# Demodulation rows spread by DMA instead of by matmul, x loads paced by group, projections between the transposes

## What was changed

The demodulation rows (64 rows of 256) are kept in a spare corner of `hid_max`, stored to DRAM once, and from group 1 on loaded into `demod_b` with a broadcast over the 64 tokens of each sequence, by two transfers on ScalarE's queue, issued a step ahead of use. The matmuls and copies that did this go (group 0 keeps them). The two halves of `y` now lie in two banks, so the second half no longer waits for the multiplication of the first. The x loads are issued group by group between the other transfers. In `transpose_xq`, three projection matmuls go between the two halves, and four instead of five come behind.

```diff
+        demod_s = hid_max[0:BATCHES, C:2 * C]
+        demod_rows = nc.dram_tensor("demod_rows", (BATCHES, C), F32, kind="Internal").ap()
...
+            def load_x(g):
+
+                n, p = num(g), g[1] % 2
+                wait_past(sp, ld_x[p], 16 * half_of(g))
+                sp.dma_start(xs[:, bass.ds(n * TT * C, TT * C)].rearrange("p (t c) -> p t c", t=TT),
+                             x[bass.ds(n * GT, GT), :].rearrange("(t p) c -> p t c", p=P)).then_inc(ld_x[p], 16)
...
+            sp.wait_ge(demod_kept, 1)
+            sp.dma_start(demod_rows, demod_s).then_inc(rows_stored, 16)
             load_xt((0, 2))
             load_xt((0, 3))
 
             sp.wait_ge(u_ready, 8)
-            for g in range(GROUPS):
-                sp.dma_start(xs_t[:, g, :].rearrange("p (t c) -> p t c", t=TT),
-                             x[g * GT:(g + 1) * GT, :].rearrange("(t p) c -> p t c", p=P))\
-                  .then_inc(ld_x if g else ld_x0, 16)
+            load_x((0, 0))
+            load_x((0, 1))
             with sp.Fori(0, GROUPS // 2 - 2) as j:
                 for s in range(2):
                     load_xt((j, s + 4))
+                    load_x((j, s + 2))
                     store((j, s))
...
-            def take_demod(g, u):
-
-                n = num(g)
-                act.wait_ge(demod_psum, 2 * n + u + 1)
-                wait_past(act, y_scaled, 2 * n)
...
-                nc.scalar.activation(demod_b[:, u, :], src[:, :], ACT.Copy).then_inc(demod_ready, 1)
+            def take_first_demod(u):
+
+                act.wait_ge(demod_psum, u + 1)
+                act.wait_ge(bias_split, 1)
+                nc.scalar.activation(demod_b[:, u, :], (hbank[1] if u else gbank[0])[:, :], ACT.Copy)\
+                  .then_inc(demod_ready, 1)
+
+            def load_demod(g):
+
+                n = num(g)
+                act.wait_ge(y_scaled, 2 * n)
+                if isinstance(n, int) and n == 1:
+                    act.wait_ge(rows_stored, 16)
+                rows = demod_rows[bass.ds(n * GB, GB), :].rearrange("(t b) c -> b t c", b=2)
+                for h in range(2):
+                    act.dma_start(demod_b[h * SEQ:(h + 1) * SEQ, :, :].rearrange("p u (h c) -> p (u h) c", h=2),
+                                  rows[h:h + 1, :, :].broadcast_to([SEQ, TT, C])).then_inc(ld_demod, 16)
...
                 if a is not None:
                     high_xq(a)
+                if a2 is not None:
+                    load_demod(a2)
...
+            nc.vector.tensor_copy(demod_s, demod_b[0:BATCHES, 0, C:2 * C]).then_inc(demod_kept, 1)
...
             def modulated(g, u):
 
                 n = num(g)
-                pe.wait_ge(sel_ready, n + 1)
                 if u == 0:
+                    pe.wait_ge(sel_ready, n + 1)
+                    pe.wait_ge(xm_ready, CK * n + CK)
                     wait_past(pe, xq_lo_ready, 2 * n)
+                else:
                     wait_past(pe, hq_rounded, TT * (n - 1))
-                else:
-                    pe.wait_ge(demod_ready, 2 * n + 1)
                 for h in range(2):
                     t = 2 * u + h
-                    pick = sel[:, t * P:(t + 1) * P]
-                    mm = nc.tensor.matmul(gbank[0][:, h * C:(h + 1) * C], pick, demod_parts[:, :],
-                                          start=True, stop=True)
-                mm.then_inc(demod_psum, 1)
-                pe.wait_ge(xm_ready, CK * n + CK)
-
-                if u == 1:
-                    pe.wait_ge(y_scaled, 2 * n + 1)
-                for h in range(2):
-                    t = 2 * u + h
-                    pick = sel[:, t * P:(t + 1) * P]
-                    o = gbank[1][:, h * C:(h + 1) * C]
+                    o = gbank[1 - u][:, h * C:(h + 1) * C]
...
-            def transpose_xq(g):
+            def transpose_xq(g, between):
...
                     else:
                         pe.wait_ge(y_scaled, 2 * n + 2)
                         wait_past(pe, z_split, n - 1)
+                        between()
...
-                    pe.wait_ge(y_scaled if u else demod_ready, 2 * (n + 2) + 2)
+                    pe.wait_ge(y_scaled, 2 * (n + 2) + (1 if u else 2))
...
-                    transpose_xq(a)
+                    transpose_xq(a, lambda: fill(3))
...
-                fill(5 if a is not None else 4)
+                fill(4)
```

More of the change, by code:

```diff
@@ L168, in adaln_ffn_program @@
         ld_ln = sem("ld_ln")
+        demod_kept = sem("demod_kept")
+        rows_stored = sem("rows_stored")
+        ld_demod = sem("ld_demod")
         ld_xt = [sem(f"ld_xt{n}") for n in range(2)]
-        ld_x0 = sem("ld_x0")
-        ld_x = sem("ld_x")
+        ld_x = [sem(f"ld_x{n}") for n in range(2)]
         stored = sem("stored")
@@ L347, in _ @@
                     load_xt((j, s + 4))
+                    load_x((j, s + 2))
                     store((j, s))
-            for n in range(GROUPS - 4, GROUPS - 1):
-                store((0, n))
+            for n in range(GROUPS - 2, GROUPS):
+                load_x((0, n))
+                store((0, n - 2))
+            store((0, GROUPS - 2))
             store((0, GROUPS - 1), 0, 2)
@@ L548, in silu @@
                 nc.scalar.activation(hid[:, :, c], cv[:, c % 4, :], ACT.Silu).then_inc(silu_done, 1)
-            def take_demod(g, u):
-                n = num(g)
-                act.wait_ge(demod_psum, 2 * n + u + 1)
-                wait_past(act, y_scaled, 2 * n)
-                if isinstance(n, int) and n == 0:
-                    act.wait_ge(bias_split, 1)
-                src = hbank[1] if isinstance(n, int) and n == 0 and u == 1 else gbank[0]
-                nc.scalar.activation(demod_b[:, u, :], src[:, :], ACT.Copy).then_inc(demod_ready, 1)
+            def take_first_demod(u):
[4 more added lines that the diff above has]
+            def load_demod(g):
+                n = num(g)
+                act.wait_ge(y_scaled, 2 * n)
[5 more added lines that the diff above has]
+                                  rows[h:h + 1, :, :].broadcast_to([SEQ, TT, C])).then_inc(ld_demod, 16)
             def gelu_chunk(g, c):
@@ L638, in step @@
             def step(j, s):
-                _, a, b, d, e = stages(j, s)
+                a2, a, b, d, e = stages(j, s)
                 setup = s if isinstance(j, int) else None
@@ L645, in step @@
                         load_table(ACT.Silu)
-                if a is not None:
-                    take_demod(a, 0)
+                if setup == -1:
+                    take_first_demod(0)
+                    take_first_demod(1)
                 for c in range(4, HC):
-                    if c == 5 and a is not None:
-                        take_demod(a, 1)
                     if b is not None:
@@ L829, in demodulate @@
                 dve.wait_ge(y_psum, 2 * n + u + 1)
-                dve.wait_ge(demod_ready, 2 * n + u + 1)
+                if isinstance(n, int) and n == 0:
+                    dve.wait_ge(demod_ready, u + 1)
+                else:
+                    dve.wait_ge(ld_demod, 32 * n)
                 wait_past(dve, xqt_psum, 2 * n)
@@ L837, in demodulate @@
                 else:
-                    nc.vector.tensor_tensor(y[:, 2 * u:2 * u + 2, :].rearrange("p t c -> p (t c)"), gbank[1][:, :],
+                    nc.vector.tensor_tensor(y[:, 2 * u:2 * u + 2, :].rearrange("p t c -> p (t c)"), gbank[1 - u][:, :],
                                             demod_b[:, u, :], ALU.mult).then_inc(y_scaled, 1)
@@ L942, in residual @@
                 dve.wait_ge(h_scale, 6 * n + 6)
-                if isinstance(n, int) and n == 0:
-                    dve.wait_ge(ld_x0, 16)
-                else:
-                    dve.wait_ge(ld_x, 16 * (GROUPS - 1))
+                dve.wait_ge(ld_x[g[1] % 2], 16 * (half_of(g) + 1))
                 for t in range(2 * u, 2 * u + 2):
@@ L1235, in modulated @@
                                          stop=False)
-                    mm = nc.tensor.matmul(o, pick, bias_parts[:, :], start=False, stop=True)
+                    mm = nc.tensor.matmul(o, sel[:, t * P:(t + 1) * P], bias_parts[:, :], start=False, stop=True)
                 mm.then_inc(y_psum, 1)
-            def transpose_xq(g):
+            def transpose_xq(g, between):
                 n = num(g)
@@ L1247, in transpose_xq @@
                     if k == 0:
-                        pe.wait_ge(demod_ready, 2 * n + 2)
+                        pe.wait_ge(y_scaled, 2 * n + 2)
                         wait_past(pe, x1t_ready, 2 * (n - 1))
```

## The computation

```python
def L0(x, w):                                # modulated linear layer
    styles = w @ (affine_w * gain).T + affine_b
    ws = weight[None, :, :] * styles[:, None, :]
    dcoefs = rsqrt(sum(ws * ws, axis=2) + 1e-08)       # one row of 256 per sequence
    y = einsum('blc,oc->blo', x * styles[:, None, :], weight)
    y = clip(y * dcoefs[:, None, :] + bias, -256, 256)
    # then a quantised feed-forward of width 1024 with a depthwise convolution and silu
    h = silu(conv1d(bit_linear(y, w1)))
    return bit_linear(h, w2)

def L1(x, mu):                               # low-rank linear layer per sequence
    U = (mu @ W_dec + b_dec).reshape(B, 257, 30)
    param = einsum('bik,kj->bij', U, V)
    z = einsum('bsd,bde->bse', x, param[:, :-1]) + param[:, -1][:, None, :]
    h = layernorm(gelu(z @ absmean(W_fc).T), ln_w, ln_b)
    return h @ absmean(W_proj).T

x = x + L0(x, cond)
x = x + L1(x, cond)
```

## Where the time went without the edit

| | before |
|---|---|
| median of three runs | 392.49 us |
| the profiled execution: time, span | 392.56 us, 390.8 us |
| TensorE busy over the span | 353.3 us (90%) |
| VectorE busy | 309.3 us (79%) |
| ScalarE busy | 278.2 us (71%) |
| GpSimd busy | 172.1 us (44%) |
| stretch 200 to 240 us: TensorE, VectorE, ScalarE busy | 38.26, 34.53, 32.04 us, granted clock 1.00 |
| ScalarE copies of demodulation rows (L558), 15 from one bank | 587 ns each |

### Its profile

How to read it: one execution, slowest core, us unless ns; L and a number is a source line. 1 busy time by engine, 2 the same in 40 slices (tenths; PEclk the granted TensorE clock), 3 DMA queues, 4 the chain that set the end, 5 groups by cost and what they waited for, 6 DMA issues and landing times. The chain is left out here.

```text
span 390.8 us, 6257 instructions
## 1 busy us (share of the span) xinstructions
PE 353.3 (90%) x1922; PEld 296.4 (76%) x1922; DVE 309.3 (79%) x604; ACT 278.2 (71%) x385; POOL 172.1 (44%) x186
## 2 busy tenths in 40 slices
PE   3689967997799899999999899989998999998995
PEld 2478956876467788877888788878887888787885
DVE  2887898799869987898879897989798885884442
ACT  1726993895799669975997679957995789682810
POOL 3031749420759306940496039711951196113131
PEclk9958986999789999999999999999999999999999
DMA  8992029100000003000210012000100010010011
GB/s 262 411 393 76 0 84 337 65 2 0 1 3 1 2 0 108 2 0 3 69 39 0 0 43 65 0 0 0 56 0 2 0 55 2 0 55 0 2 54 54
DMA packets 13415, 21.91 MB, mean 56 GB/s; under 512 B 1744, under 2 KB 10576, under 8 KB 12752
## 3 DMA queue, kind: packets, MB, share of 16 engines
q1 hardware_dynamic: 12816, 21.42, 15.4%
q10 hardware_dynamic: 576, 0.20, 0.4%
HBM read 17.42 MB, written 4.19 MB: 55 GB/s over the span
## 5 line engine op out<-in xcount | busy, mean ns | idle before, releaser
L1397 PE MATMUL pbank<-wst,gelu 128*128 128x258 f32 x512 | 124.1, 385 | 0.1
L1397 PEld LDWEIGHTS pbank<-wst,gelu 128*128 128x128 f32 x512 | 93.1, 190 | 11.8 <-issue 0.2
L431 POOL TENSOR_TENSOR rstd<-ln_stat,minus_half 128x1 f32<-128x1 f32 x32 | 17.9, 561 | 138.0 <-DVE ln_stat L989 138.0
L548 ACT ACTIVATE hid<-cv 128x512 f32<-128x512 f32 x64 | 71.1, 1167 | 0.9 <-DVE cv L896 0.2
L888 DVE SCALAR_TENSOR_TENSOR cv<-hbank,convw_s,cv 128x504 f32<-128x504 f32 x64 | 47.2, 740 | 18.5 <-ACT cv L541 18.0
L541 ACT ACTIVATE cv<-hbank,convb_s,convw_s 128x512 f32<-128x512 f32 x64 | 48.9, 777 | 12.6 <-PE hbank L1277 9.8
L622 ACT ACTIVATE hq<-hq_int 128x1024 bf16<-128x1024 int8 x32 | 36.2, 1133 | 23.4 <-DVE hq_int L935 23.4
L1277 PE MATMUL hbank<-xq_hi,w1q 128*128 128x512 f32 x128 | 44.7, 432 | 2.6 <-DVE xq_lo L880 2.2
L452 POOL TENSOR_TENSOR square_sum<-square_sum,square 128x512 f32<-128x512 f32 x36 | 46.1, 1280 | 1.8
L896 DVE SCALAR_TENSOR_TENSOR cv<-hbank,convw_s,cv 128x504 f32<-128x504 f32 x64 | 46.8, 734 | 0.0
L1277 PE MATMUL hbank<-xq_lo,w1q 128*128 128x512 f32 x128 | 42.8, 417 | 0.0
(11 more groups left out here) (160 smaller groups left out, 593.1 us busy)
## 6 DMA issues: line engine op xcount, KB each, us to landing
xt_in<-in_x_t SPq DMA_DIRECT2D x8, 512.0 KB, 5.5
xs<-in_x SPq DMA_DIRECT2D x8, 512.0 KB, 8.0
xs<-in_dec_w SPq DMA_DIRECT2D x1, 3840.0 KB, 16.5
out<-xs SPq DMA_DIRECT2D x7, 512.0 KB, 3.1
hid<-in_w_t SPq DMA_DIRECT2D x1, 1024.0 KB, 8.0
gelu<-in_w_t SPq DMA_DIRECT2D x1, 1024.0 KB, 18.5
gelu<-in_fc_t SPq DMA_DIRECT2D x1, 1024.0 KB, 19.9
gelu<-in_proj_t SPq DMA_DIRECT2D x1, 1024.0 KB, 12.0
```

Of the source, the lines that this page charges most:

```text
L548: nc.scalar.activation(hid[:, :, c], cv[:, c % 4, :], ACT.Silu).then_inc(silu_done, 1)
L1397: nc.tensor.matmul(pj[:, 0:C + 2], gelu[:, p, c, t * P:(t + 1) * P], wst[:, c, :], start=(c == 0), stop=(c == HC - 1))
```

## Measured

Change in run time: +1.0%.

The changed kernel takes 397.46 us (median of 20 runs, 394.79 to 400.27) where the kernel before takes 393.5 us (20 runs): a ratio of 1.010, 95% interval 1.008 to 1.012. The profiled executions are one run of each: 395.51 us with a span of 393.5 us, against 392.56 us with 390.8; so the traces show 2.7 us of the 4 us between the medians. TensorE is still busy for 90% of it (352.9 us), VectorE for 79% (311.2 us); ScalarE fell to 69% (270.8 us).

A forecast was written before the change was run, and what follows sets the result against it. The prediction took TensorE to bound the middle stretch (38.26 of 40 us busy). Gains of 7 and about 1 us, less 0.3 and 2 us at the start, made 5.7 us less: 387.0 us, between 382.5 and 392.0.

The forecast's parts named there:

- 7 us less: Five steps with projections: demodulation matmuls removed and projections run in the idle gap, together 1.4 us less in each.
- two transfer issues: ScalarE, per group: it loses its two copies and gains the issues of two transfers; no time was put on this.
- bound by TensorE: Middle stretch: TensorE's removed work and waits shorten the step, as long as VectorE (34.53 us) and ScalarE (32.04) keep up.
- The sum: Whole kernel: 8 us gained in the steps, less 0.3 and 2 us at the start, so 5.7 us less.
- a wait behind the shared bank: TensorE, second pair of demodulation matmuls: 0.49 us with this wait included, 197.32 to 197.81, part of 0.72 us per group.
- the 2 us: Start: store queued behind weight loads to about 30 us, ScalarE waiting, broadcast due before group 1's demodulation; 2 us lost.
- VectorE's extra copy: Start: one more copy on VectorE, costing about 0.3 us.
- The feared stall of 9 us: Start: store lands after 35 us, stalling ScalarE and VectorE 9 us or more; loop gains half; about 398 us; slower: 0.10.
- the paced x loads bring no gain: x loads, issued with more than a step of lead: no gain expected from pacing them.

## Review

### Why the prediction was wrong

**The main cause: the three projections were put behind the wait that they were meant to fill.** The prediction let three projection matmuls run in the 0.98 us in which TensorE waits for VectorE's split of z, between the first and the second token transposes, and counted about 0.7 us per step for it. But in `transpose_xq` the call `between()` stands after the waits for the second transposes, not in the gap. TensorE took its instructions in that order: the projections, whose inputs were ready, waited for the split of z too (1.47 us in the step looked at), and then held the second transposes up for another 1.38 us. The proof is one line: with `between()` moved ahead of the waits and all else as changed, the kernel took 390.98 us, 0.9949 of the kernel before, where the change took 397.46 us, 1.010. Taking the projections out from between the transposes altogether gave 392.84 us (1.0013), and putting only them into the kernel before made it slower, 395.38 us (1.0059). Over the five steps that have projections the trace of the change is 3.1 us longer than the one before, where the prediction counted 7 us less. The Trainium skill, page "TensorE: Matmul & The Clock Gate", section "The mechanism", has matmuls start and end in program order; the trace agrees, with six records of ready projections held for 1.47 us by a wait of other matmuls.

**Their size was misread as well.** The prediction took three projections to be 3 of the 8 records that lasted 1.91 us, 0.72 us. Each projection is two records: the profile has 512 records for 8 groups x 32 projections. Three are 6 records and 1.4 us, more than the 0.98 us of the gap that they were to fill.

**The transfer issues were given no price.** The prediction set ScalarE's two copies off against "two transfer issues". In size that was close: the two issues hold ScalarE for 1.41 us, the two copies took 0.59 us each. In place it was not: the issues stand between ScalarE's copy of the second transposes and its gelus, which TensorE's next fc matmuls wait for, and the copies had stood elsewhere. Moving the issues behind the eight gelus alone gave 393.31 us (1.0037), so 0.6% of the 1.0%; with the projections out from between the transposes as well it was 391.64 us (0.9961) instead of 392.84 us (1.0013), so 0.5%. The two faults stand on one path, from the split of z through the transposes, ScalarE's copy, the gelus and the fc matmuls to VectorE's next reduction, that of the hidden layer's maximum: 6.23 us before, 7.73 with the change, 7.14 without the early issues, 6.37 without the projections in `transpose_xq`, 6.22 without both. The Trainium skill, page "Perfetto Trace Analysis", section "DMA Instruction — HWDGE (DVE, Sync)", says that the issuing sequencer is free only when the descriptors are generated; the trace agrees, with the gelus idle for 1.21 us behind the issues and none where they stand later.

**That the step is "bound by TensorE" was the reasoning under it all, and it failed.** TensorE was busy for 38.26 of 40 us, and the prediction counted every microsecond taken from it as one off the step, as long as VectorE and ScalarE keep up. But its projections are filler: it runs them while others work. In the kernel with the projections out from between the transposes and the issues late, the four matmuls per group that spread the demodulation rows, put back on TensorE, left the time where it was: 391.52 against 391.64 us, a step of 40.06 against 40.05 us. The sum counted 0.72 us per group for them and for a wait behind the shared bank; the 0.46 us of the matmuls themselves were worth nothing there, and the wait was not put back by itself. TensorE's time counts only in part: where the projections moved ahead of the wait let the hidden layer start 0.9 us earlier behind the reduction, about 0.5 us per step arrived. That a chain through VectorE, ScalarE and TensorE closes the step, and no engine by itself, is read from the traces and not shown by a run.

What the rest of the change gained was 0.43 us per step, in the kernel without both faults (391.64 us). The traces show where it may come from: before, VectorE's multiplication by the rows came only behind ScalarE's copy (196.31 to 196.89 us in this step), although the profile names no engine for the wait, and with the loaded rows it does not wait. The first line is from the kernel before, the second from the one without both faults:

```profile
196.98 0.69 DVE L838 TENSOR_TENSOR y<-gbank,demod_b 128x512 f32<-128x512 f32 x1 [1.33 <-issue]
197.64 0.69 DVE L866 TENSOR_TENSOR y<-gbank,demod_b 128x512 f32<-128x512 f32 x1
```

Of these 1.33 us per step VectorE gave 0.6 back in longer waits for ScalarE's activations on the hidden layer's product and 0.5 in longer busy time. The copies gone, the two banks and the paced x loads were not parted.

**The start: the path was right, the 2 us were not seen at its end.** The prediction put 2 us on the stored rows, for which ScalarE would wait, and 0.3 us on VectorE's extra copy. The store was issued at 20.8 us and landed at 30.1 us, as expected behind the weights, and ScalarE's first activation on the hidden layer's product came 3.2 us later than before (31.60 against 28.39). VectorE made most of that up: the first multiplication by the loaded rows came 0.4 us later (35.7 against 35.3 us), and by 120 us the changed kernel was 0.6 us ahead. One trace does not fix so small a price. From the multiplication of group 0 to that of group 1 the six traces of kernels with stored rows have 18.7 to 19.6 us, the two without 18.2 and 18.4. The feared stall of 9 us did not happen; the slower result came from the loop, the part counted as gain.

**What was right:** that the store would land before 35 us and that ScalarE would wait for it. That the paced x loads bring no gain was not tested: the pacing was not undone by itself, so a share of it within the 0.4% gained by the kernel without both faults stays open. So does what the projections ahead of the wait and the late issues give together.

### What to carry to other kernels

Filler work helps only if it stands ahead of the wait it is to hide: look at the order of waits and instructions on the engine, not at the place between two operations, and check in the trace whether the filler itself shows the wait. A busy share of 95% does not say that an engine bounds a loop, when part of its work is filler; ask which chain closes the step, here from VectorE's split through TensorE and ScalarE to its next reduction, and price every instruction put on that chain, transfer issues too. Put issues on an engine where it waits anyway: here behind the gelus, where ScalarE waits 1.93 us for VectorE.

### What the runs showed of the hardware

Some small VectorE operations took longer where GpSimd worked beside them. In the changed kernel, in a loop step (GpSimd busy from 207.15 to 212.96 us):

```profile
211.05 0.57 DVE L882 TENSOR_TENSOR y_stat<-y_stat,floor 128x4 f32<-128x4 f32 x1
...
211.87 0.43 DVE L886 TENSOR_TENSOR y_stat<-y_stat,levels 128x4 f32<-128x4 f32 x1
...
212.43 0.68 DVE L890 TENSOR_SCALAR y<-y,y_stat 128x256 f32<-128x256 f32 x1
...
293.25 0.16 DVE L882 TENSOR_TENSOR y_stat<-y_stat,floor 128x4 f32<-128x4 f32 x1
...
293.66 0.16 DVE L886 TENSOR_TENSOR y_stat<-y_stat,levels 128x4 f32<-128x4 f32 x1
...
293.95 0.33 DVE L890 TENSOR_SCALAR y<-y,y_stat 128x256 f32<-128x256 f32 x1
```

The last three lines are a later step, where GpSimd had stopped at 292.55 us: 0.65 us against 1.68 us for the same three operations, so 1.0 us of VectorE's time. The two reciprocals between them took 0.18 us in both steps. The kernel before has 0.69 us for the first of them in its own loop step at 210.10 us, so it pays part of this too. The Trainium skill, page "SBUF — State Buffer", section "Who interferes with whom", has a VectorE instruction with two SBUF inputs contend with a GpSimd instruction that reads SBUF; the trace agrees for the first two operations, which have two inputs (0.57 and 0.43 us against 0.16), but no run here tried it alone. An issue of a 256 KB broadcast of 1 KB rows took 0.60 to 0.70 us of ScalarE's queue (14 issues in the changed kernel, median 618 ns; in the other traces single ones up to 1.37 us), about as much as the 587 ns of the copy it replaced.
